# LayerNorm statistics by ScalarE row sums in place of VectorE's batch-norm instructions

**Profile.** One profiled execution on the slowest core, in us unless ns is written; L12 is line 12 of the kernel. 1 busy time (PEld: TensorE's weight loads), 2 busy tenths in 40 slices (PEclk: granted clock), 3 DMA queues, 4 the chain that ended last, 5 costly groups with the idle time before them and its releaser, 6 DMA issues.

```text
span 2766.5 us, 34600 instructions
## 1 busy us (share of the span) xinstructions
PE 2313.6 (84%) x9510; PEld 1336.4 (48%) x9510; DVE 2273.5 (82%) x3144; ACT 1488.8 (54%) x2417; POOL 1809.8 (65%) x1418
## 2 busy tenths in 40 slices
PE   5668777798979889798988889798987989798886
PEld 2435353554545454454545455454544545454432
DVE  3899999899899989898999979898899989888200
ACT  3554646465654746565564656556574656545221
POOL 2556767557576767768676766767686676669442
PEclk8878788799989999898999989899999999999998
DMA  3873412324233434435343444534444353456875
GB/s 121 277 264 95 155 59 58 96 77 134 73 122 112 138 118 116 132 111 145 114 146 103 123 132 109 145 104 148 115 121 128 105 155 107 126 153 183 217 209 152
DMA packets 192570, 366.27 MB, mean 132 GB/s; under 512 B 22912, under 2 KB 22912, under 8 KB 192384
## 3 DMA queue, kind: packets, MB, share of 16 engines
q1 hardware_dynamic: 144272, 263.26, 29.8%
q0 software_dynamic: 28672, 67.13, 11.3%
q10 hardware_dynamic: 19440, 33.69, 3.4%
HBM read 212.73 MB, written 151.26 MB: 132 GB/s over the span
## 4 chain that ended last, share of the span: by engine, by line
PE 33%; DVE 24%; POOL 15%; issue 14%; ACT 11%; DMA 2%; SPq 0%; DVEq 0%; POOLq 0%; another core or an unknown queue 0%; ACTq 0%
DVE h L1069 13%; PE bank L1240 12%; PE bank L1244 11%; POOL u L785 9%; PE bank L1255 7%; DVE acc L1077 6%; ACT bank L930 4%; PE bank L1235 3%; DVE xc L1100 2%; ACT L930 1%; ACT xc L982 1%; POOL row_scratch L872 1%; PE bank L1317 1%; POOL row_scratch L870 1%; POOL x_out L885 1%
## 5 line engine op out<-in xcount | busy, mean ns | idle before, releaser
L785 POOL TENSOR_TENSOR u<-xc,b_ring 128x1024 f32<-128x1024 f32 x512 | 1230.2, 2419 | 644.4 <-DVE h L1069 434.9
L930 ACT ACTIVATE bank<-dt,neg_a 128x512 f32<-128x512 f32 x1024 | 701.6, 689 | 799.4 <-DVE h L1069 686.4
L1255 PE MATMUL bank<-ident,h 128*128 128x128 f32 x4096 | 643.4, 292 | 240.5 <-DVE h L1069 137.5
L1255 PEld LDWEIGHTS bank<-ident,h 128*128 128x128 f32 x4096 | 511.2, 150 | 559.4 <-DVE h L1069 206.2
L1069 DVE TENSOR_TENSOR_SCAN h<-bank,h_last,u 128x512 f32<-128x512 f32 x512 | 652.7, 1276 | 93.8 <-ACT bank L930 52.6
L1077 DVE SCALAR_TENSOR_TENSOR acc<-bank,ct,acc 128x512 f32<-128x512 f32 x960 | 696.5, 726 | 7.7 <-PE bank L1255 7.5
L1069 DVE TENSOR_TENSOR_SCAN h<-bank,u 128x512 f32<-128x512 f32 x512 | 620.9, 1215 | 92.8 <-ACT bank L930 54.6
L1240 PE MATMUL bank<-w_exp,xeT 128*128 x764 | 381.6, 623 | 43.5 <-ACT xeT L1038 20.5
L1244 PE MATMUL bank<-w_exp,xeT 128*128 x764 | 362.1, 596 | 0.0
L1240 PE MATMUL bank<-xnT,w_in 128*128 128x512 f32 x512 | 257.4, 627 | 9.2 <-DVE acc L1077 3.6
L1244 PE MATMUL bank<-xnT,w_in 128*128 128x512 f32 x512 | 242.3, 596 | 0.0
(11 more groups left out here) (149 smaller groups left out, 2193.1 us busy)
## 6 DMA issues: line engine op xcount, KB each, us to landing
b_ring<-b_scratch SPq DMA_DIRECT2D x256, 256.0 KB
xe<-row_scratch SPq DMA_DIRECT2D x165, 256.0 KB
result_scratch<-ye SPq DMA_DIRECT2D x165, 256.0 KB
row_scratch<-x_out ACTq DMA_DIRECT2D x32, 1024.0 KB, 5.4
x<-in_x SPq DMA_DIRECT2D x66, 256.0 KB, 4.3
x_scratch<-x SPq DMA_DIRECT2D x64, 256.0 KB, 2.4
xn<-in_x SPq DMA_DIRECT2D x62, 256.0 KB, 3.7
x_out<-x_scratch SPq DMA_DIRECT2D x44, 256.0 KB, 4.6
```

The costliest lines, as they stand in the source:

```text
L785: nc.gpsimd.tensor_tensor(out=u[:, at:at + 2, :], in0=xc[:, half, 2 * k:2 * k + 2, :], in1=b_ring[:, n % ROWS:n % ROWS + 1, :].to_broadcas ...
L930: nc.scalar.activation(decay_bank(j, n, c)[:], dt[:, half, :], ACT.Exp, scale=neg_a[:, c, n:n + 1]).then_inc(decay_ready, 1)
L1255: last = nc.tensor.transpose(ps[:, k * P:(k + 1) * P], tile(k), ident[:])
```

**Timings so far.**

| | of the profiled execution |
|---|---|
| own time, span | 2766.5 us |
| TensorE matmul busy | 2313.6 us (84%) |
| VectorE busy | 2273.5 us (82%) |
| GpSimd busy | 1809.8 us (65%) |
| ScalarE busy | 1488.8 us (54%) |
| chain that ended last, by engine | PE 33%, DVE 24%, POOL 15%, issue 14%, ACT 11%, DMA 2% |

**Computes.**

```python
def _layernorm(x, axis=-1, eps=1e-05):
    m = jnp.mean(x, axis=axis, keepdims=True)
    v = jnp.var(x, axis=axis, keepdims=True)
    return (x - m) / jnp.sqrt(v + eps)
...
def step(h, inp):                       # 1024 steps, state 512 x 16
    xt, Bt, Ct, dt = inp
    dA = jnp.exp(dt[:, :, None] * A[None])
    h = dA * h + dt[:, :, None] * Bt[:, None, :] * xt[:, :, None]
    y = jnp.einsum('bdn,bn->bd', h, Ct)
    return (h, y)
...
x = x + _L0_attn_ref(_layernorm(x, axis=-1), ...)   # in_proj, conv, SiLU, x_proj, the scan above, gate, out_proj
x = x + _L0_ffn_ref(_layernorm(x, axis=-1), ...)    # router over 8 experts, top 2, one 512x512 product each
```

**Change tried.** For each of the 128 norm tiles, VectorE's BATCH_NORM_STATS2 and BATCH_NORM_AGGREGATE are gone. ScalarE computes instead a row sum (a Copy of the 128 x 512 tile with `accum_out`), the negative mean (a Copy of one column, scaled by -1/D), and the row sum of squared deviations (a Square with the mean as bias, again with `accum_out`); the two full-width outputs go to a scratch tile `square` that nothing reads. Each of the three waits for the one before by a semaphore. GpSimd's first step scales the sum by 1/D and adds eps in one instruction, and its instruction that negated the mean is gone (two of the three small ones and the product stay). The first norm's statistics stand at the same places as before; the second norm's are a step of their own, one place behind the residual. In the last post stage (j = 16) the places of the gate product, residual, statistics, reciprocal root and norm are moved as well. The declarations of tiles and semaphores are cut from the diff.

```diff
--- before.py
+++ after.py
@@ -72,6 +72,7 @@
         "out_project": [10.75, 11.89, 14.71, 15.84],
         "out_project_end": [10.81, 11.99, 14.86, 16.34],
         "residual": [12.98, 15.77, 16.24, 18.77],
+        "stat2": [13.98, 16.77, 17.24, 19.77],
         "rstd2": [19.16, 21.93],
         "store_x1": [9.29, 13.61, 17.19, 19.53],
         "norm2": [18.17, 18.67, 22.72, 24.06],
@@ -146,13 +147,14 @@
         "end_load_res": [0.7, 7.69, 8.52, 9.85],
         "end_y_T": [2.3, 3.1, 5.72, 7.18],
         "end_y_skip": [5.6, 9.82, 10.21, 14.44],
-        "end_y_gate": [3.51, 4.54, 5.04, 18.62],
+        "end_y_gate": [5.7, 9.9, 10.3, 14.6],
         "end_out_project": [10.86, 11.48, 15.7, 16.38],
         "end_out_project_end": [11.35, 11.82, 15.95, 16.49],
-        "end_residual": [24.77, 26.49, 26.81, 27.92],
-        "end_rstd2": [30.38, 57.05],
+        "end_residual": [16.4, 17.0, 17.8, 18.8],
+        "end_stat2": [16.5, 17.1, 17.9, 18.9],
+        "end_rstd2": [17.3, 19.1],
         "end_store_x1": [3.27, 9.96, 12.1, 15.35],
-        "end_norm2": [15.83, 17.39, 18.6, 20.8],
+        "end_norm2": [17.4, 17.5, 19.2, 20.8],
         "end_norm2_T": [16.8, 19.32, 23.15, 26.65],
         "end_norm2_evict": [17.5, 19.63, 23.32, 25.79],
         "end_router": [17.2, 20.84, 24.24, 33.34],
...
@@ -766,12 +769,10 @@
                         two = slice(2 * k, 2 * k + 2)
                         pool.wait_ge(stat_ready, p * Q + 2 * k + 2)
                         wait(pool, xn_ready, (p - 1) * Q + 2 * k + 2)
-                        nc.gpsimd.tensor_scalar(veps[:, two, :], mv[:, two, 1:2], LN_EPS, None, ALU.add).then_inc(veps_ready, 1)
+                        nc.gpsimd.tensor_scalar(veps[:, two], spread[:, two], 1.0 / D, LN_EPS, ALU.mult, ALU.add).then_inc(veps_ready, 1)
                         pool.wait_ge(veps_ready, p * 2 + k + 1)
-                        nc.gpsimd.tensor_tensor(out=rstd[:, two], in0=veps[:, two, 0], in1=minus_half[:], op=ALU.pow).then_inc(rstd_ready, 1)
-                        nc.gpsimd.tensor_scalar(mean[:, two], mv[:, two, 0], -1.0, None, ALU.mult).then_inc(mean_ready, 1)
+                        nc.gpsimd.tensor_tensor(out=rstd[:, two], in0=veps[:, two], in1=minus_half[:], op=ALU.pow).then_inc(rstd_ready, 1)
                         pool.wait_ge(rstd_ready, p * 2 + k + 1)
-                        pool.wait_ge(mean_ready, p * 2 + k + 1)
                         nc.gpsimd.tensor_tensor(out=shift1[:, two], in0=mean[:, two], in1=rstd[:, two], op=ALU.mult).then_inc(shift_ready, 1)
                     elif s[0] == "u":
                         n, k = s[1], s[2]
@@ -813,12 +814,10 @@
                         two = slice(2 * k, 2 * k + 2)
                         pool.wait_ge(stat2_ready, r * Q + 2 * k + 2)
                         wait(pool, xn2_ready, (r - 1) * Q + 2 * k + 2)
-                        nc.gpsimd.tensor_scalar(veps2[:, two, :], mv2[:, two, 1:2], LN_EPS, None, ALU.add).then_inc(veps2_ready, 1)
+                        nc.gpsimd.tensor_scalar(veps2[:, two], spread2[:, two], 1.0 / D, LN_EPS, ALU.mult, ALU.add).then_inc(veps2_ready, 1)
                         pool.wait_ge(veps2_ready, r * 2 + k + 1)
-                        nc.gpsimd.tensor_tensor(out=rstd2[:, two], in0=veps2[:, two, 0], in1=minus_half[:], op=ALU.pow).then_inc(rstd2_ready, 1)
-                        nc.gpsimd.tensor_scalar(mean2[:, two], mv2[:, two, 0], -1.0, None, ALU.mult).then_inc(mean2_ready, 1)
+                        nc.gpsimd.tensor_tensor(out=rstd2[:, two], in0=veps2[:, two], in1=minus_half[:], op=ALU.pow).then_inc(rstd2_ready, 1)
                         pool.wait_ge(rstd2_ready, r * 2 + k + 1)
-                        pool.wait_ge(mean2_ready, r * 2 + k + 1)
                         nc.gpsimd.tensor_tensor(out=shift2[:, two], in0=mean2[:, two], in1=rstd2[:, two], op=ALU.mult).then_inc(shift2_ready, 1)
                     elif s[0] == "gate_weights":
                         g, pos = GROUP_OF[r]
@@ -912,6 +911,7 @@
             nc.scalar.dma_start(b_router[:], router_b.rearrange("(a n) -> a n", a=1).to_broadcast([P, E])).then_inc(weights_loaded, 16)
             act.wait_ge(zeros_ready, 1)
             zeros = x_out[:, 0, :].rearrange("p (a d) -> p a d", a=1)
+            squared = [0, 0]
 
             def steps_of(j, half, pair, steps):
                 p, r = j + 1, j - 1
@@ -941,6 +941,31 @@
                         n = s[1]
                         act.wait_ge(scanned, (j * N + n + 1) * C)
                         nc.scalar.activation(h_last[:, n, :], h[:, n % 2, :, T - 1], ACT.Copy).then_inc(h_kept, 1)
+                    elif s[0] == "norm_stat":
+                        q = s[1]
+                        if p == 0:
+                            act.wait_ge(first_loaded[q], 16)
+                        else:
+                            act.wait_ge(x_loaded[q % 2], 16 * (2 * (p - 1) + q // 2 + 1))
+                        wait(act, stat_ready, squared[0])
+                        wait(act, stat2_ready, squared[1])
+                        nc.scalar.activation(square[:], xn_of(p, q), ACT.Copy, accum_out=total[:, q:q + 1]).then_inc(total_ready, 1)
+                        act.wait_ge(total_ready, p * Q + q + 1)
+                        nc.scalar.activation(mean[:, q:q + 1], total[:, q:q + 1], ACT.Copy, scale=-1.0 / D).then_inc(mean_ready, 1)
+                        act.wait_ge(mean_ready, p * Q + q + 1)
+                        nc.scalar.activation(square[:], xn_of(p, q), ACT.Square, bias=mean[:, q:q + 1], accum_out=spread[:, q:q + 1]).then_inc(stat_ready, 1)
+                        squared[0] += 1
+                    elif s[0] == "stat2":
+                        q = s[1]
+                        wait_used(act, j, ("out_project", q))
+                        wait(act, stat_ready, squared[0])
+                        wait(act, stat2_ready, squared[1])
+                        nc.scalar.activation(square[:], x1[:, q, :], ACT.Copy, accum_out=total2[:, q:q + 1]).then_inc(total2_ready, 1)
+                        act.wait_ge(total2_ready, r * Q + q + 1)
+                        nc.scalar.activation(mean2[:, q:q + 1], total2[:, q:q + 1], ACT.Copy, scale=-1.0 / D).then_inc(mean2_ready, 1)
+                        act.wait_ge(mean2_ready, r * Q + q + 1)
+                        nc.scalar.activation(square[:], x1[:, q, :], ACT.Square, bias=mean2[:, q:q + 1], accum_out=spread2[:, q:q + 1]).then_inc(stat2_ready, 1)
+                        squared[1] += 1
                     elif s[0] == "norm_apply":
                         q = s[1]
                         act.wait_ge(shift_ready, p * 2 + q // 2 + 1)
@@ -1076,16 +1101,6 @@
                         wait_summed(dve, i, m - 1, q)
                         nc.vector.scalar_tensor_tensor(out=acc[:, q, :], in0=hT_bank(k)[:], scalar=ct[:, ip, q, m:m + 1],
                                                        in1=acc[:, q, :], op0=ALU.mult, op1=ALU.add).then_inc(summed, 1)
-                    elif s[0] == "norm_stat":
-                        q = s[1]
-                        if p == 0:
-                            dve.wait_ge(first_loaded[q], 16)
-                        else:
-                            dve.wait_ge(x_loaded[q % 2], 16 * (2 * (p - 1) + q // 2 + 1))
-                        nc.vector.bn_stats(out=stat[:, q, :], in_=xn_of(p, q)).then_inc(stat_half, 1)
-                        dve.wait_ge(stat_half, p * Q + q + 1)
-                        wait(dve, shift_ready, p * 2 + q // 2 - 1)
-                        nc.vector.bn_aggr(out=mv[:, q, :], in_=stat[:, q, :]).then_inc(stat_ready, 1)
                     elif s[0] == "conv":
                         c, k = s[1], s[2]
                         away = k + 1
@@ -1132,11 +1147,6 @@
                         ps, free = wait_full(dve, j, ("out_project", q))
                         dve.wait_ge(res_loaded[q], 16 * (r + 1))
                         nc.vector.tensor_tensor(out=x1[:, q, :], in0=ps[:], in1=x1[:, q, :], op=ALU.add).then_inc(free, 1)
-                        wait_used(dve, j, ("out_project", q))
-                        nc.vector.bn_stats(out=stat2[:, q, :], in_=x1[:, q, :]).then_inc(stat2_half, 1)
-                        dve.wait_ge(stat2_half, r * Q + q + 1)
-                        wait(dve, shift2_ready, r * 2 + q // 2 - 1)
-                        nc.vector.bn_aggr(out=mv2[:, q, :], in_=stat2[:, q, :]).then_inc(stat2_ready, 1)
                     elif s[0] == "gate_logits":
                         q = s[1]
                         base = r * GATE_STEPS + 2 * q
```

More of the change, by code:

```diff
@@ L385, in mamba_moe_kernel @@
         xn = sb("xn", [P, 2, D])
-        stat = sb("stat", [P, Q, 6])
-        mv = sb("mv", [P, Q, 2])
-        veps = sb("veps", [P, Q, 1])
+        total = sb("total", [P, Q])
+        spread = sb("spread", [P, Q])
+        square = sb("square", [P, D])
+        veps = sb("veps", [P, Q])
         rstd = sb("rstd", [P, Q])
@@ L410, in mamba_moe_kernel @@
         x1 = sb("x1", [P, Q, D])
```

(10 more changed lines are left out.)

**Estimate beforehand.** Most of the span was taken as bounded by TensorE and VectorE in turn. Some 36 us freed on the path less 20 us for delayed decays gave 16 us faster, 2750 us, range 2706 to 2806.

**After the run.** Slower: a run takes 1.0% more time than it did.

The changed kernel takes 2799.53 us (2789.98 to 2802.53) beside 2769.12 us for the kernel before, a ratio of 1.0101 with a 95% interval of 1.0079 to 1.0123: it is 1.0% slower, about 28 us.

What follows compares the result with a forecast made beforehand.

Steps and rivals of the forecast that it cites:

- What is freed on the path: VectorE time freed that counts on the path: 4 early stages of about 6 us, 12 of about 1 us, some 36 us.
- the share on the chain: Early stages, VectorE leading: second norm's statistics are 2.2% of a 195 us stretch, about 4 us of the chain.
- the added share of the first norm: Early stages: the first norm's statistics add some to the 4 us, making about 6 us a stage.
- The later stages: Twelve stages where TensorE is busy 20.00 of 20 us: only two tiles' freed time counts, about 1 us a stage.
- ScalarE's price: ScalarE pays near 1.9 us a tile, 240 us in all; occasionally delayed decays cost 1.2 us a stage, 20 us.
- The fullness: Middle stretch of 20 us: six tiles add 11.4 us to ScalarE's 9.53 us, giving 20.9 us, just full.
- The strongest way to the other side: ScalarE over full in the middle stretch, VectorE and TensorE waiting 4 us net in 16 stages: about 2794 us; slower 0.33.

**Why the prediction was wrong.**

Forecast were 2750 us and a gain of 16 us; measured is a loss of 28 us (ratio 1.0101), and neither the direction nor the likeliest time held, though 2799.53 us is within the stated range of 2706 to 2806. The main cause is ScalarE's time. The change puts 1.93 us a tile on ScalarE for some 0.9 us that it takes off VectorE, and ScalarE, in order, must also deliver the decay tiles for which VectorE's scans wait. In stages 0 to 15 (without the first stage, -1, in which nothing is scanned, and the last post stage, 16) this was measured apart: with ScalarE's passes added and VectorE's statistics kept, the kernel took 39 us more; with the statistics left out on both engines it took 12.5 us less; moved from one to the other it took 9.4 us more. The rest of the 28 us is lost in the first stage, 7.3 us, and in the last post stage, about 10 us. That the length of the work does it in stages 0 to 15 was shown by cutting it with every instruction, wait and place kept: 1.93, 1.53 and 1.13 us a tile gave +9.4, +1.4 and -6.9 us, and VectorE's wait for decay tiles was 230.5, 194.4 and 164.3 us, beside 137.5 us with no statistics at all.

- **What is freed on the path: mis-sized.** The prediction took 36 us, 6 us in each of four early stages and 1 us in each of twelve later ones. Leaving the statistics out altogether in stages 0 to 15 gave 12.5 us: in its profiled execution 8.6 us up to the end of stage 3 and only 1.5 us in the next eleven stages. This is the step that failed most, by some 24 us. It was read rightly that TensorE bounds the middle (20.00 of 20 us busy, with the statistics and without); but about 4 us of the second norm's statistics on the chain of waits, and 2 us added for the first norm's without a row for it, were taken as the saving of a stage. The 4 us were read in a stretch of 195 us, and stages 1 and 2 take 144 and 145 us, so they are some 3 us a stage. Left out, all statistics together shortened stages 1, 2 and 3 by 3.2, 3.0 and 2.2 us and stage 0 by 0.1 us. So the share on the chain was near the worth of a stage, and the added share of the first norm was worth nothing that can be seen. The later stages, taken at 1 us each, gave 1.5 us together.
- **ScalarE's price: right for the tile and near for the middle.** 1.9 us a tile was forecast and 1.93 measured. The prediction took off 20 us for delayed decay tiles; with VectorE relieved the passes cost 22 us in stages 0 to 15 (from 12.5 us faster to 9.4 us slower). The fullness was overstated: 20.9 of 20 us was the estimate for the crowded stretch, with six tiles; 17.30 us were measured, with five of them inside, and since ScalarE's busy time grows by 1.6 us a tile a sixth would make some 19. VectorE's wait for decay tiles rose from 107 to 227 us, which is what it was freed of and more.
- **The first stage: left out.** The sum counted sixteen like stages. In the first, nothing is scanned, and each microsecond until the first projections counts in full. ScalarE began its first tile at 6.32 us where VectorE had begun at 3.72 us, took two tiles after another instead of VectorE's faster pace, and the second pair was normalised at 19.97 instead of 12.21 us. The end of this stage is 7.3 us later, and with VectorE's statistics back in the first stage and the last post stage it is where it was before, to 0.1 us.
- **The last post stage: left out.** The change moves its places, and the prediction priced nothing there. The moved places alone, with all statistics on VectorE, made the kernel 10.8 us slower (interval 5.5 to 16 us; 5.7 us by the medians), so they cost, but whether they make all of the loss at the end stays open. GpSimd meets the second norm's reciprocal root before gathers that it used to do in the meantime, waits for 18.11 and 8.44 us in the full change, and TensorE is busy 22.53 of the following 40 us instead of 35.08.
- **The sum.** -12.5 + 21.9 in the middle, +7.3 at the start and about 10 at the end make +27, beside 28 measured. The prediction had -36 + 20 and no edges: of the 44 us between forecast and result some 24 lie in what is freed, 2 in ScalarE's price, 7 in the first stage and 10 in the last post stage.
- **The strongest way to the other side** was named rightly in kind, ScalarE over full so that VectorE waits for decay tiles, and its time (2794 us) is near, but by luck. It was to come from 4 us in each of sixteen stages, said to be net of the gain, and its sum takes the gain of 36 us off once more; without that it would be 2830 us. The traces show 0.9 us a stage in the middle, and more than half of the loss lies at the two ends. TensorE did not wait longer for normed tiles in all: its waits for them and their transposes are 68 us before and 67 us after.
- **TensorE's clock: not considered.** It does not make the loss, as the full change was granted more of it than the kernel before (0.928 to 0.934 over its runs, against 0.918 to 0.931). But it hides a part: in runs of the kernel before, 0.001 of clock goes with 1.4 us, and an estimate for equal clock puts the change in stages 0 to 15 at +19 us instead of +9.4, ScalarE's passes added at +28 instead of +39, and the statistics left out at -7 instead of -12.5. What moved the clock stays open.
- **A theory of the aftermath that fell.** The trace suggested that one place was to blame, the first tile's statistics ahead of a decay tile that VectorE awaits. Alone on ScalarE that tile cost 6 us, and the other seven without it 17 us, more than all eight together (9.4 us) by ratios whose intervals touch. At equal clock the estimates are 7, 12 and 19 us, so the two parts add: the first tile costs more than an eighth, but no single place makes the loss.

**What to carry to other kernels.**

Work moved from a busy engine to a less busy one is priced by what waits for the second engine, not by its idle share: here ScalarE was idle 46% of the span, and each added microsecond a tile still cost, since its queue also feeds the scans. Read what the receiving engine delivers next after each place where work is put in, and take a removed instruction as worth its time only until the next engine bounds the stretch. Compare the granted clock of two kernels before differences of a few us are put down to their engines. Price the first and the last stage on their own: they held more than half of this loss.

**What was not expected of the hardware.**

- A wide pass with an accumulator output shows as two instructions, and the read of the accumulator takes 186 to 191 ns whether the pass was 512 or 32 columns wide. Cut from 512 to 32 columns, a Copy still takes 222 to 225 ns (625 before) and a Square with a mean as bias 321 to 322 ns (723 before), so five instructions over almost nothing still take 1.13 us a tile, more than the 0.69 + 0.18 us in which VectorE computes both statistics of 512 columns.
- The Copy with an accumulator output (625 ns) is faster than ScalarE's copy with a column as scale (708 ns); the Square with a column as bias takes 723 ns. The Trainium skill ("ScalarE: Activation LUTs", What ACT_TABLE_LOAD costs) puts a pointer operand at about 93 ns; here the differences are 83 and 98 ns.
